# Row scatters of a routed feed-forward kernel held in step with TensorE

**Profiler page.** How to read it: one execution, slowest core, us unless ns; L and a number is a source line. 1 busy time by engine, 2 the same in 40 slices (tenths; PEclk the granted TensorE clock), 3 DMA queues, 4 the chain that set the end, 5 groups by cost and what they waited for, 6 DMA issues and landing times.

```text
span 375.8 us, 7087 instructions
## 1 busy us (share of the span) xinstructions
PE 252.1 (67%) x2210; PEld 181.2 (48%) x2210; DVE 239.4 (64%) x653; ACT 216.6 (58%) x491; POOL 158.7 (42%) x155
## 2 busy tenths in 40 slices
PE   0765597633896298669585488868778686786950
PEld 0443464422574065345352466657567565664530
DVE  5799967940881878485992347666576665755630
ACT  3439799960573564334352587757767576663450
POOL 1000000574062006675787006656566565665580
PEclk9999969985786599988899889999999999989895
DMA  8993000121021002248123642444354444111194
GB/s 251 377 341 127 1 2 0 58 103 72 0 75 43 2 1 80 94 132 248 69 74 113 211 141 65 130 121 131 101 129 125 127 125 130 36 47 41 35 112 58
DMA packets 24036, 38.78 MB, mean 103 GB/s; under 512 B 3760, under 2 KB 15024, under 8 KB 23440
## 3 DMA queue, kind: packets, MB, share of 16 engines
q1 hardware_dynamic: 15264, 22.97, 20.3%
q0 software_dynamic: 8736, 15.34, 14.0%
HBM read 22.97 MB, written 19.66 MB: 113 GB/s over the span
## 4 chain that ended last, share of the span: by engine, by line
PE 26%; DVE 22%; issue 19%; ACT 15%; another core or an unknown queue 8%; DMA 4%; DVEq 2%; SPq 1%; POOL 0%; ACTq 0%
DMA rows<-in_x 4%; DVE hid L945 3%; PE bank L369 3%; ACT w_full L611 3%; PE bank L367 3%; PE bank L368 3%; DVE hid_lo L952 3%; PE bank L382 2%; ACT n1T L622 2%; PE bank L384 2%; ACT n L522 2%; ACT rows L536 2%; PE bank L383 2%; ACT w_split L554 2%
## 5 line engine op out<-in xcount | busy, mean ns | idle before, releaser
L992 POOL DMA_INDIRECT table<-rows,place x64 | 69.8, 1090 | 127.5 <-DVE place L770 76.3
L1012 POOL DMA_INDIRECT out<-w_full x78 | 79.8, 1023 | 69.9 <-DVE w_full L957 52.1
L428 PE MATMUL bank<-w_split,hid_hi 128*128 x156 | 31.2, 222 | 30.9 <-DVE hid_lo L952 25.8
L957 DVE SCALAR_TENSOR_TENSOR w_full<-bank,o_scale,w_full 128x256 f32<-128x256 f32 x39 | 18.9, 483 | 40.2 <-remote 31.5
L414 PE MATMUL bank<-xT_hi,w_split 128*128 128x256 f16 x156 | 43.7, 280 | 0.0
L415 PE MATMUL bank<-xT_lo,w_split 128*128 128x256 f16 x156 | 43.6, 280 | 0.0
L416 PE MATMUL bank<-xT_hi,w_split 128*128 128x256 f16 x156 | 43.5, 279 | 0.0
L627 ACT ACTIVATE hid_hi<-hid 128x512 f16<-128x512 f32 x39 | 24.6, 630 | 31.7 <-DVE hid L945 25.3
L382 PE MATMUL bank<-w_split,hid_hi 128*128 128x128 f16 x128 | 25.0, 233 | 24.1 <-DVE hid_lo L902 21.2
L582 ACT ACTIVATE n1T<-bank,g_scale 128x512 f32<-128x512 f32 x32 | 21.5, 686 | 26.7 <-PE bank L369 18.9
L945 DVE SCALAR_TENSOR_TENSOR hid<-bank,h_scale,n1T 128x512 f32<-128x512 f32 x39 | 29.1, 747 | 6.9 <-issue 4.4
(11 more groups left out here) (127 smaller groups left out, 687.9 us busy)
## 6 DMA issues: line engine op xcount, KB each, us to landing
w_full<-table SPq DMA_DIRECT2D x39, 264.0 KB
rows<-in_x SPq DMA_DIRECT2D x8, 512.0 KB, 6.7
w_full<-in_weights SPq DMA_DIRECT2D x3, 1152.0 KB, 10.1
table<-in_pads SPq DMA_DIRECT2D x1, 2112.0 KB, 10.2
table<-in_pads SPq DMA_DIRECT2D x8, 264.0 KB
out<-rows POOLq DMA_DIRECT2D x6, 256.0 KB, 6.1
out<-w_full POOLq DMA_INDIRECT x78
table<-rows,place POOLq DMA_INDIRECT x64
```

Source lines behind the costliest of these rows:

```text
L428: mm(o, hid_hi[k][:, slot], w_of(2, e, 0, c), start=(c == 0), stop=False)
L992: g.indirect_dma_start(table[:, :], bass.IndirectOffsetOnAxis(ap=place[:, i:i + 1], axis=0), rows[:, i, :], None).then_inc(done, 16)
L1012: g.indirect_dma_start(out[:, :], bass.IndirectOffsetOnAxis(ap=x_in[k][:, s, 2 * D:2 * D + 1].bitcast(I32), axis=0), x_in[k][:, s, 0:D], N ...
```

**Old kernel.**

| | before |
|---|---|
| time, median of 3 runs (lowest, highest) | 378.35 us (378.2, 379.88) |
| the profiled execution: time, span | 377.64 us, 375.8 us |
| TensorE busy | 252.1 us, 67% of the span |
| VectorE busy | 239.4 us, 64% |
| ScalarE busy | 216.6 us, 58% |
| GpSimd busy | 158.7 us, 42% |
| row scatters (L992) | 64, 69.8 us busy, 1,090 ns mean |
| chain of waits, by engine | PE 26%, DVE 22%, issue 19%, ACT 15% |

**Task.**

```python
def attn(x, A, B, C, D):
    a = jnp.diagonal(A)
    Bu = jnp.einsum('sd,bld->lbs', B, x)
    # h_t = a * h_(t-1) + Bu_t, over the 512 steps
    _, hs = jax.lax.scan(step, h0, Bu)
    return jnp.einsum('ds,lbs->bld', C, hs) + D * x

def ffn(x):                                  # 8192 x 128
    shared_out = swiglu(x, shared_gate, shared_up, shared_down)
    logits = x @ gate_w.T
    top_id, score = argmax(logits), sigmoid(max(logits))
    xs = x * score[:, None]
    routed = sum(swiglu(where(top_id == e, xs, 0), r_gate[e], r_up[e], r_down[e]) for e in range(8))
    return shared_out + routed

x = x + attn(layernorm(x), A, B, C, D)
x = x + ffn(layernorm(x))
```

**Patch.** In front of each second one of the 24 scatters of the first phase GpSimd waits for a count that one of TensorE's next products raises: y, the transposes of n1, Bu, the transposes of n2, and so on in the order of TensorE's program. In the block phase the third of a block's four scatters waits until TensorE has finished gate and up of the block two further on.

```diff
@@ -998,11 +998,32 @@
             pool.wait_ge(s_rowset, 1)
             g.tensor_copy(row_id.bitcast(I32), ids[:]).then_inc(s_idset, 1)
             pool.wait_ge(s_idset, 1)
+            def keep_step(i):
+                q = GROUP * (i // GT) + 2 * GROUP
+                turn = i % GT
+                if turn == 2:
+                    pool.wait_ge(s_y, q + 1)
+                if turn == 4:
+                    pool.wait_ge(s_t1, 2 * min(q + 2, PAIRS))
+                if turn == 6:
+                    pool.wait_ge(s_bu, min(q + 2, PAIRS))
+                if turn == 8:
+                    pool.wait_ge(s_t2, 2 * q + 1)
+                if turn == 10:
+                    pool.wait_ge(s_y, q + 2)
+                if turn == 12:
+                    pool.wait_ge(s_t1, 2 * min(q + 3, PAIRS))
+                if turn == 14:
+                    pool.wait_ge(s_bu, min(q + 3, PAIRS))
+
             for i in range(LATE * BT):
+                keep_step(i)
                 scatter_row(i, s_first_rows[i % 4])
             for b in range(EARLY):
                 pool.wait_ge(s_base, b + 1)
                 for t in range(BT):
+                    if t == 2 and b + 2 < FIRST:
+                        pool.wait_ge(s_u, (b + 3) * FC)
                     scatter_row(block_of(b) * BT + t, s_scattered[t])
```

**Estimate beforehand.** The prediction took TensorE, stalled in the first phase beside the row scatters, as what the rest waits for: 378.35 - 10.6 = 367.75 us, a little less for the clock, so 367.5 us; range 361 to 374 us.

**Outcome.** New time over old: 0.972, so faster.

| | before | after |
|---|---|---|
| time, median | 379.12 us (378.2 to 382.12) | 366.94 us (365.97 to 368.14) |
| ratio | | 0.972, 95% interval 0.967 to 0.977 |
| span of the profiled execution | 375.8 us | 366.4 us |

The kernel is faster by 2.8%. The ratio makes 10.6 us of the 379.12, its interval 8.8 to 12.4 us; the two medians lie 12.2 us apart, inside that interval.

The account below looks back on a forecast made before the run.

Parts of the forecast that it names:

- Where TensorE waits: First phase, second group's logits: TensorE stalls on nothing computed; next transpose starts 15.2 us after the skips end.
- The size: Second group's logits: stall shrinks from a burst of sixteen's 15.2 us to a burst of eight's 4.6, saving 10.6 us.
- The step that missed: Third group's logits, first phase: the burst of eight scatters and its 4.6 us stall stay as they were.
- the clock: TensorE's granted clock: dips less after the change, taking the sum from 367.75 to 367.5 us.
- Scatters 0 to 7 unbroken: First phase: waits for y, n1's transposes and Bu are met by 74.64 us, so only the ninth scatter waits.
- The block phase counted as nothing: Block phase: the third scatter's wait is mostly met already, so no gain or loss is counted.
- The rival: Block phase: new wait holds ten blocks 2.6 us each, GpSimd ends 26 us later, about 394 us; chance of slower 0.07.
- The reading of the cause: First phase, beside the row scatters: TensorE's instructions arrive late behind the scatters' traffic; stall of 15.2 us.

**Why the prediction of 367.5 us was right, and which of its steps were not.**

**The main cause.** The gain comes from one wait: the ninth row scatter waits for a transpose behind the second group's logits, and so the burst of sixteen scatters ends after eight. While the long burst ran, TensorE was held back in the logits until the burst was over, 15.2 us for a stretch that takes 1.2 without scatters; with the change the stretch takes 4.1. With this wait alone, of all that the change adds, the ratio was 0.9736, against 0.972 for the whole change; with the block phase's waits alone it was 1.0008. By which path the scatters hold TensorE back is not known.

**Where TensorE waits.** The prediction read from the timeline that the first phase's logits stall on nothing that is computed. It was right: "issue" stands ahead of the slow matmuls, and the last of them starts 2.3 us after the end of the burst's last scatter before the change, and 1.2 us after it with the change.

**The size.** It set the burst of sixteen (15.2 us) against the third group's burst of eight (4.6 us) and took the difference, 10.6 us. The block phase starts 10.6 us earlier (129.48 to 118.87 us). The parts that make this up are not quite those of the sum. The first stretch of logits saved 11.1 us and not 10.6, and it began 0.5 us later in the profiled execution after (77.19 in place of 76.69). That these two cancel is luck.

**The step that missed.** The prediction said that the third group keeps its burst of eight and its stall as it was. That stretch grew by 1.5 us, from 4.6 to 6.1. About as much came back in the time between the two stretches of logits, 20.9 us before and 19.3 after: there TensorE's granted clock was 0.77 of full speed before and 0.91 after (each is a mean over its two levels, 2.4 and 1.2 GHz), and y, the transposes of n2 and those of n1 on the chain went from 1.65, 1.04 and 1.54 us to 1.16, 0.59 and 1.09, together 1.4 us. Before, TensorE had been busy for only 3.0 of the 15.2 us of the stall ahead of that. The prediction had named the clock, and gave it 0.25 us. That gain and growth come out alike need not be luck. The third group's stretch ended 2.1 us after its burst's last scatter before, and 2.0 after, so what TensorE had gained on the way there it lost again by waiting for the burst. This is read from the two traces, and no run tests it.

**Scatters 0 to 7 unbroken.** The waits for y, the transposes of n1 and Bu were met when GpSimd came to them, as predicted: in the trace after, the first eight scatters are 0.3 us apart, and the first idle time is the ninth's, 2.81 us.

**The block phase counted as nothing.** This was right. The rival, in which the new wait holds each of ten blocks for 2.6 us and the time ends at 394, did not come: with these waits alone the ratio was 1.0008 (0.9974 to 1.0043), and in neither trace that has them does GpSimd stand at one of them.

**The reading of the cause.** The prediction said that TensorE's instructions arrive late "behind the scatters' traffic". That it is the bytes moved is wrong. With rows of 32 bytes in place of 1,056 the same burst held the logits for 14.4 us, and the scatters moved 0.04 MB in place of 1.50. The number of rows in a scatter was 128 all the while, so whether it is the rows or GpSimd's own work for a scatter is not told apart. That nothing but the supply of instructions is late fits what was seen, but it isn't shown. For it speaks that the stall isn't tied to the logits: with two bursts of twelve scatters behind the logits it stood in the transposes of n1 and n2 (time ratio 0.9675), and with the logits cut in two halves of 24 it stood in y (0.9939), one product each 0.7 to 2.1 us until the burst was over. In the stretches of logits that stall, the first 22 to 27 matmuls, each with its weight load, run at nearly full speed; of the logits cut in two, the first 24 of the second group ran freely with two transposes behind them.

The Trainium skill, Advanced Engine Details and Errata (Engine Queue Depths), gives TensorE a queue of 64 instructions. The 44 to 54 recorded instructions that run first come near to that; no run here shows the queue itself. The Trainium skill, Runtime: NRT & Kernel Launch (Instruction fetch mechanics), says that an engine's instructions come in blocks of 16 KiB through a DMA queue of its own, mostly hidden behind the work. The trace agrees on the size for one of its two instruction queues, which moved 20 packets with 0.33 MB; the other moved 16 with 0.13 MB, half as much each. But no packet of an instruction queue lies between 77 and 92 us in the run with rows of 32 bytes, and the stall there ended at 91.42 all the same, so the late arrival of such a packet is not what it waits for.

**What stays open.** By which path a scatter holds other engines back. It is not the bytes, and not the logits as such; the stall comes and ends with an unbroken row of scatters on GpSimd. Such a row alone is not enough: with the change, the ninth to the sixteenth scatter are also eight in a row (82.42 to 92.29 us), and beside them no idle time without a releaser is longer than 0.34 us on TensorE, VectorE or ScalarE. With pauses after the sixth, twelfth and twentieth scatter the logits ran freely and TensorE stood for no more than 1.04 us without a releaser, but ScalarE stood for 6.96 us with nothing to wait for on the core and went on 1.7 us after the last scatter of the eight then under way; the ratio was 0.9673. So breaking the bursts further moved the stall to another engine, and the ratio's interval (0.963 to 0.9716) overlaps that of the change. Which part of GpSimd's issue of a scatter does it was not tried.

**What to carry to other kernels.**

Idle time marked "issue" in front of cheap matmuls, one each 0.7 to 2.1 us, beside an unbroken row of indirect DMAs on GpSimd, is worth looking for: in these traces the last such product starts 1.2 to 2.6 us after the row's end, whatever TensorE is doing. A single wait that ends the row early (here for a product behind the stalled stretch) got most of the time back here. GpSimd had slack for it: before the change it had 25.5 us of idle time between the first phase's scatters and the block phase; how it goes without such slack was not tried. Breaking the row up further, or moving the stalled work, mostly moved the stall: three other arrangements ended between 0.967 and 0.994, none of them better than the change's 0.972 by more than the noise.

**What the runs showed of the hardware that was not expected.**

- A scatter of 128 rows costs GpSimd 0.97 us and comes again each 1.27 us, and a burst of sixteen holds TensorE's logits about as long with 32 bytes a row as with 1,056 (14.4 and 15.3 us for the same 48 matmuls).
- Engines other than TensorE also stand without a releaser beside the scatters: ScalarE for 6.96 us with the three pauses, VectorE for 7.00 us with two bursts of twelve. In the kernel before, ScalarE's timeline shows it in the block phase, where it goes on 1.1 us after a scatter that ended at 157.86 us:

```profile
153.90 0.63 ACT L587 ACTIVATE hid_hi<-hid 128x512 f16<-128x512 f32 x1 [0.35 <-issue]
158.93 1.27 ACT L582 ACTIVATE n1T<-bank,g_scale 128x512 f32<-128x512 f32 x2 [4.40 <-remote]
```

- The steps of a stalled stretch have a period of their own: the gaps between logits matmuls are 0.71 us or two or three times that, while the scatters come each 1.27 us.
